# Attention epilogue by blocks over 17 steps, with scores 29 units ahead of the values

### What is the reference?

```python
scores = einsum('bqd,bkd->bqk', Q, K) * scale
h = h + einsum('bqk,bkd->bqd', softmax(scores), V)
x = layernorm(h)                         # eps 1e-5
probs = softmax(x @ gate_w + gate_b)     # 8 experts
idx, prb = argmax(probs), max(probs)
pos = (cumsum(one_hot(idx), axis=0) * one_hot(idx)).sum(-1) - 1   # slot in the expert, capacity limited
# ... then two matmuls per expert over its slots, and h + y * prb
```

### What was edited?

Scores run 29 units ahead of the values instead of 25 (31 score slots instead of 27), subtraction 7 instead of 4, exponent 5 instead of 3, the high part 3 instead of 2, the low part 2 instead of 1; the ring of high and low parts keeps its 4 places. The epilogue's class value, statistics, root, normalisation, transposes and column copies are done after each block of 256 queries (2 tiles) and not after each pair (4 tiles); the two column copies become one that is wider. Routing is cut into two pieces and so are the slots, and the pieces are spread over 17 steps instead of 13. The evacuation's scaling is folded into the sum before the reciprocal. Scaling of the class weight moves to ScalarE. The tokenizer's input buffer now shares memory with the score slots, and the next image's first strips are loaded near the end of the attention and not at its start.

```diff
-LEAD = 25
+LEAD = 29
 SLOTS = LEAD + 2
 RING = 4
 CLS_STEP = 13
-STEPS = TOTAL + LEAD + 14
+STEPS = TOTAL + LEAD + 18
...
-    nc.vector.tensor_tensor(rs, g.ps[:, 0:2, D], w, ALU.add)
+    nc.vector.scalar_tensor_tensor(out=rs, in0=g.ps[:, 0:2, D], scalar=g.sc[:, 5:6], in1=w, op0=ALU.mult, op1=ALU.add)
     dve.drain()
     nc.vector.reciprocal(rs, rs)
-    dve.drain()
-    nc.vector.tensor_tensor(cc, rs, w, ALU.mult)
-    nc.vector.tensor_scalar(rs, rs, g.isc[:, 5:6], None, ALU.mult)
     dve.drain()
     for u in range(2):
         t = j % 2 * 2 + u
         nc.vector.scalar_tensor_tensor(out=g.row[:, t, D:2 * D], in0=g.ps[:, u, 0:D], scalar=g.rs[:, t:t + 1],
                                        in1=g.hb[:, t], op0=ALU.mult, op1=ALU.add)
+    nc.vector.tensor_tensor(g.ck_c[:, half], rs, w, ALU.mult)
     dve.drain().then_inc(s.freed, 1)
...
+def ep_class_value(nc, g, s, dve, j):
+
+    for t in range(j % 2 * 2, j % 2 * 2 + 2):
+        nc.vector.scalar_tensor_tensor(out=g.row[:, t, D:2 * D], in0=g.c_v[:], scalar=g.ck_c[:, t:t + 1],
+                                       in1=g.row[:, t, D:2 * D], op0=ALU.mult, op1=ALU.add)
     dve.drain().then_inc(s.o, 1)
...
+def ep_sums(nc, g, s, dve, k):
+
+    np_, tiles = rows_at(k)
+    for t in tiles:
+        nc.vector.bn_stats(g.st[0:np_, t], g.row[0:np_, t, D:2 * D])
+    dve.drain()
+
+
+def ep_stats(nc, g, s, dve, k):
+
+    np_, tiles = rows_at(k)
+    for t in tiles:
+        nc.vector.bn_aggr(g.mv[0:np_, t], g.st[0:np_, t])
+    dve.drain()
+    at = slice(tiles[0], tiles[-1] + 1)
+    nc.vector.tensor_scalar(g.var[0:np_, at], g.mv[0:np_, at, 1], EPS, None, ALU.add)
     dve.drain().then_inc(s.var2, 1)
...
+def ep_norm(nc, g, s, dve, k):
+    np_, tiles = rows_at(k)
+    dve.wait_ge(s.rstd2, k + 1)
+    for t in tiles:
         nc.vector.tensor_scalar(g.row[0:np_, t, 0:D], g.row[0:np_, t, D:2 * D], g.mv[0:np_, t, 0:1],
                                 g.rstd[0:np_, t:t + 1], ALU.subtract, ALU.mult)
     dve.drain().then_inc(s.z, 1)
...
+def ep_turn(nc, g, s, pe, k):
+
+    np_, tiles = rows_at(k)
+    pe.wait_ge(s.z, k + 1)
+    for c in range(DC):
+        for u, t in enumerate(tiles):
+            mm = nc.tensor.transpose(g.ps[:, MISC, (2 * c + u) * P:(2 * c + u) * P + np_],
+                                     g.row[0:np_, t, c * P:(c + 1) * P], g.ident[0:np_, 0:np_])
...
     dve.drain()
+
+
+def ep_choose(nc, g, s, dve, n, np_, nt):
...
+    dve.drain().then_inc(s.counted, 1)
+
+
+def ep_numbers(nc, g, s, dve, n, np_, nt):
...
+def rows_at(k):
+
+    return (1, range(1)) if k == 0 else (P, range((k - 1) % 2 * 2, (k - 1) % 2 * 2 + 2))
+
+
+def ended(t, after):
 
     if t - after == CLS_STEP:
         return 0
     j = valued(t, after)
-    return j // 2 + 1 if j is not None and j % 2 else None
+    return None if j is None else j + 1
+
+
+def closed(t, after):
+
+    k = ended(t, after)
+    return None if k is None or k % 2 else k // 2
...
-            if b + 1 < B:
-                for k in range(2):
-                    load_strip(g, a, sp, b + 1, k, k, s.early)
...
+            else:
+
+                sp.wait_ge(s.p_lo2, TOTAL // SLOTS * SLOTS + 4)
+                for k in range(2):
+                    load_strip(g, a, sp, b + 1, k, k, s.early)
...
-                if closed(t, 2) is not None:
-                    ep_pool_root(nc, g, s, pool, closed(t, 2), *size(closed(t, 2)))
-                if 0 <= t - LEAD + 1 < TOTAL:
-                    low(t - LEAD + 1)
+                if 0 <= t - LEAD + 2 < TOTAL:
+                    low(t - LEAD + 2)
+                k = ended(t, 4)
+                if k is not None:
+                    ep_pool_root(nc, g, s, pool, k)
                 n = closed(t, 6)
                 if n is not None and n < NQB:
                     bias(n + 1)
-                n = closed(t, 13)
+                n = closed(t, 17)
                 if n is not None:
                     ep_pool_table(nc, g, s, pool, n, size(n)[1])
...
+                if 0 <= t - LEAD + 5 < TOTAL:
+                    weights(t - LEAD + 5)
                 if 0 <= t - LEAD + 3 < TOTAL:
-                    weights(t - LEAD + 3)
-                if 0 <= t - LEAD + 2 < TOTAL:
-                    high(t - LEAD + 2)
+                    high(t - LEAD + 3)
...
-                for c in range(DC):
-                    n = closed(t, 4 + 2 * c)
-                    if n is not None:
-                        ep_columns(nc, g, s, act, n, c, *size(n))
-                n = closed(t, 9)
+                    nc.scalar.activation(g.ck_e[:], g.ck_d[:], ACT.Exp, scale=g.score[:])
+                    act.drain()
+                    nc.scalar.activation(g.ck_w[:, j % 2], g.ck_e[:], ACT.Copy, scale=g.sc[:, 5:6])\
+                        .then_inc(s.ck_exp, 1)
+                k = ended(t, 8)
+                if k is not None:
+                    ep_columns(nc, g, s, act, k)
+                n = closed(t, 11)
                 if n is not None:
...
-                if 0 <= t - LEAD + 4 < TOTAL:
-                    subtract(t - LEAD + 4)
+                if 0 <= t - LEAD + 7 < TOTAL:
+                    subtract(t - LEAD + 7)
...
-                n = closed(t, 1)
-                if n is not None:
-                    ep_class_value(nc, g, s, dve, n, *size(n))
-                    ep_stats(nc, g, s, dve, n, *size(n))
-                n = closed(t, 3)
-                if n is not None:
-                    ep_norm(nc, g, s, dve, n, *size(n))
-                n = closed(t, 8)
+                j = valued(t, 2)
+                if j is not None:
+                    ep_class_value(nc, g, s, dve, j)
+                k = ended(t, 2)
+                if k is not None:
+                    ep_sums(nc, g, s, dve, k)
+                k = ended(t, 3)
+                if k is not None:
+                    ep_stats(nc, g, s, dve, k)
+                k = ended(t, 5)
+                if k is not None:
+                    ep_norm(nc, g, s, dve, k)
+                n = closed(t, 10)
                 if n is not None:
                     ep_centre(nc, g, s, dve, n, *size(n))
-                n = closed(t, 10)
+                n = closed(t, 12)
                 if n is not None:
                     ep_route(nc, g, s, dve, n, *size(n))
-                n = closed(t, 12)
+                n = closed(t, 13)
+                if n is not None:
+                    ep_choose(nc, g, s, dve, n, *size(n))
+                n = closed(t, 15)
                 if n is not None:
                     ep_slots(nc, g, s, dve, n, *size(n))
+                n = closed(t, 16)
+                if n is not None:
+                    ep_numbers(nc, g, s, dve, n, *size(n))
...
-                for c in range(DC):
-                    n = closed(t, 3 + 2 * c)
-                    if n is not None:
-                        pe.wait_ge(*free)
-                        ep_turn(nc, g, s, pe, n, c, *size(n))
-                        free = (s.z_t, n * DC + c + 1)
-                n = closed(t, 7)
+                k = ended(t, 7)
+                if k is not None:
+                    pe.wait_ge(*free)
+                    ep_turn(nc, g, s, pe, k)
+                    free = (s.z_t, k + 1)
+                n = closed(t, 9)
                 if n is not None:
                     ep_logits(nc, g, s, pe, n, *size(n))
                     free = (s.l_sub, n + 1)
-                n = closed(t, 11)
+                n = closed(t, 14)
                 if n is not None:
                     pe.wait_ge(*free)
                     ep_prefix(nc, g, s, pe, n, *size(n))
-                    free = (s.slots, n + 1)
+                    free = (s.counted, n + 1)
...
-    g.x_in = kept.take([P, 2, DC, QB], F32)
 
     strips = Arena(g.arena, kept.at)
+    g.x_in = strips.take([P, 2, DC, QB], F32)
```

More of the change, by code:

```diff
@@ L698, in ep_class_row @@
     dve.drain().then_inc(s.freed, 1)
+    dve.sem_inc(s.o, 1)
 def ep_evacuate(nc, g, s, dve, j):
     n, half = j // 2 + 1, slice(j % 2 * 2, j % 2 * 2 + 2)
-    w, rs, cc = g.ck_w[:, j % 2], g.rs[:, half], g.ck_c[:, half]
+    w, rs = g.ck_w[:, j % 2], g.rs[:, half]
     dve.wait_ge(s.pv, (j + 1) * UNITS)
@@ L721, in ep_evacuate, with ep_pool_root @@
                                        in1=g.hb[:, t], op0=ALU.mult, op1=ALU.add)
+    nc.vector.tensor_tensor(g.ck_c[:, half], rs, w, ALU.mult)
     dve.drain().then_inc(s.freed, 1)
[L725 to L729, removed]
-    dve.drain().then_inc(s.o, 1)
-def ep_stats(nc, g, s, dve, n, np_, nt):
-    stats(nc, dve, g, g.row[:, :, D:2 * D], nt, np_)
-    dve.drain().then_inc(s.var2, 1)
[L738 to L745, removed]
+def ep_class_value(nc, g, s, dve, j):
+    for t in range(j % 2 * 2, j % 2 * 2 + 2):
+        nc.vector.scalar_tensor_tensor(out=g.row[:, t, D:2 * D], in0=g.c_v[:], scalar=g.ck_c[:, t:t + 1],
+                                       in1=g.row[:, t, D:2 * D], op0=ALU.mult, op1=ALU.add)
+    dve.drain().then_inc(s.o, 1)
+def ep_sums(nc, g, s, dve, k):
```

(59 more changed lines are left out.)

### What did one profiled run look like?

The page is one execution under the profiler, slowest core; times in us unless marked ns, Lnnn a source line. Parts: engine busy times, 40 slices in busy tenths (PEclk is TensorE's granted clock), DMA queues, the critical chain, the costliest instruction groups (busy, mean ns, idle before and its releaser), DMA issues. The chain is left out here.

```text
span 2733.7 us, 49913 instructions
## 1 busy us (share of the span) xinstructions
PE 2331.1 (85%) x18646; PEld 1825.9 (67%) x18646; DVE 1700.9 (62%) x3327; ACT 1425.3 (52%) x2410; POOL 1067.5 (39%) x995
## 2 busy tenths in 40 slices
PE   3889999998989984879999899899984788888986
PEld 1446887887878863446888788787873455555654
DVE  4882666566566562893665656666563577777765
ACT  2344655555556552445555555555552555555553
POOL 0242344444444452243344444444443244444442
PEclk9999999999999997999999999999996899999998
DMA  2000000010010011100000100100021233333220
GB/s 82 31 31 24 1 18 20 28 32 17 17 32 17 17 32 52 42 31 9 9 17 17 32 17 17 32 26 20 19 61 39 76 85 85 95 88 95 76 50 20
DMA packets 87758, 103.08 MB, mean 38 GB/s; under 512 B 30733, under 2 KB 65814, under 8 KB 87532
## 3 DMA queue, kind: packets, MB, share of 16 engines
q1 hardware_dynamic: 71980, 69.66, 8.6%
q0 software_dynamic: 13376, 30.34, 4.1%
q10 hardware_dynamic: 2176, 0.01, 0.0%
HBM read 59.14 MB, written 45.21 MB: 38 GB/s over the span
## 5 line engine op out<-in xcount | busy, mean ns | idle before, releaser
L681 PE MATMUL ps<-arena 128*128 128x256 f16 (+4 forms) x3136 | 899.2, 287 | 79.0 <-DVE arena L1552 40.6
L682 PE MATMUL ps<-arena 128*128 128x256 f16 (+4 forms) x3136 | 898.7, 287 | 0.0
L683 PE MATMUL ps<-arena 128*128 128x256 f16 (+4 forms) x3136 | 897.3, 286 | 0.0
L943 POOL TENSOR_TENSOR arena<-arena 128x512 f16<-128x512 f32 x512 | 557.4, 1094 | 725.4 <-ACT arena L984 718.2
L1122 PE MATMUL ps<-arena 128*128 128x257 f16 x2048 | 570.1, 278 | 102.0 <-POOL arena L943 93.6
L973 ACT ACTIVATE arena<-ps 128x512 f32<-128x512 f32 x512 | 305.9, 598 | 642.0 <-PE ps L683 641.7
L1030 DVE TENSOR_TENSOR arena<-ps,arena 128x512 f32<-128x512 f32 x480 | 330.8, 689 | 485.8 <-ACT arena L973 485.0
L1124 PE MATMUL ps<-arena 128*128 128x257 f16 x2048 | 567.7, 277 | 0.0
L1123 PE MATMUL ps<-arena 128*128 128x256 f16 x2048 | 567.1, 277 | 0.0
L681 PEld LDWEIGHTS ps<-arena 128*128 128x128 f16 (+1 forms) x3136 | 310.0, 99 | 184.6 <-issue 70.1
L978 ACT ACTIVATE arena<-arena,score 128x512 f32<-128x512 f32 x512 | 365.5, 714 | 46.1 <-DVE arena L1018 46.1
(11 more groups left out here) (234 smaller groups left out, 2555.1 us busy)
## 6 DMA issues: line engine op xcount, KB each, us to landing
token_rows<-arena SPq DMA_DIRECT2D x16, 1026.0 KB
arena<-in_L_ffn_w SPq DMA_DIRECT2D x16, 1024.0 KB, 14.9
arena<-in_xT SPq DMA_DIRECT2D x16, 512.0 KB, 4.1
residual_rows<-arena SPq DMA_DIRECT2D x16, 512.0 KB, 2.9
arena<-residual_rows SPq DMA_DIRECT2D x16, 512.0 KB, 4.4
out_tokens<-arena SPq DMA_DIRECT2D x16, 512.0 KB
arena<-token_rows,arena POOLq DMA_INDIRECT x88, 4.1
out_tokens<-arena POOLq DMA_INDIRECT x88
```

The source lines that it names most:

```text
L681: nc.tensor.matmul(out, x_hi, y_hi, start=start and i == 0, stop=False)
L682: nc.tensor.matmul(out, x_hi, y_lo, start=False, stop=False)
L683: last = nc.tensor.matmul(out, x_lo, y_hi, start=False, stop=stop and i == len(parts) - 1)
L943: pool.tensor_tensor(g.pl[:, v % RING], kept(v), g.ph[:, v % RING], ALU.subtract).then_inc(s.p_lo2, 1)
```

### What were the times without the change?

| what | value |
|---|---|
| time of the runs, median | 2733.95 us |
| profiled execution: own time / span | 2735.38 / 2733.7 us |
| TensorE matmul busy | 2331.1 us, 85% |
| VectorE busy | 1700.9 us, 62% |
| ScalarE busy | 1425.3 us, 52% |
| GpSimd busy | 1067.5 us, 39% |
| mean granted TensorE clock | 0.948 |
| attention of the two images, roughly | 270 to 1050 us and 1265 to 2080 us |

### What happened to the run time?

Change in run time: -4.9%.

The kernel takes 2600.69 us, the median of four runs (2595.30 to 2601.39), against 2733.76 us before: a ratio of 0.9508, with a 95% interval of 0.9492 to 0.9523, or 133 us less.

A forecast was written before the change was run, and what follows sets the result against it. TensorE was taken to set the pace, with two holes per pair of query blocks. Removing 85 us of value idle, 25 us of clock loss and 5 us of last epilogues gave 2734 - 115 = 2619 us, between 2588 and 2672.

The forecast's parts named there:

- TensorE sets the pace outside the holes: Steady attention: a slice with nothing holding TensorE up is full, 6.25 us with 60 matmuls; a step of 24 takes 2.5 us.
- the burst delays the low part: Both holes per pair: epilogue and table work delays subtraction through low part; the value idles 93.6 us for the low part.
- four table issues would fit: Slot table on GpSimd: with seven steps of slack for subtraction and two for the low part, four 0.99 us issues fit.
- The sum: Whole kernel: 85 us value idle, 25 us clock and 5 us last epilogues make 115 us, from 2734 to 2619 us.
- The value's idle time: Value matmul in the attention: of 102.0 us idle, 85 should go; the rest stays at the ends.
- The clock: Slices around the second hole: 1.7 us lost for each of some 15 pairs, 25 us, should go with the hole.
- The last epilogues: End of each image: losing the scaling and half the tile work saves about 2.5 us, 5 us for both.
- The strongest way to the other side: Row store after step 13: at 18 us, TensorE waits 8 us in 16 pairs, 2747 us; chance of slower 0.06.

### Why was the prediction right on the time, and wrong on what held the hole?

The forecast was 2619 us, a gain of 115 us, with a range of 2588 to 2672 us; the kernel takes 2600.69 us, a gain of 133 us.

**Main cause.** In the kernel before, TensorE stood still twice in each pair of blocks: 3.2 us where the epilogue begins, and 3.0 us where GpSimd issues the slot table, with a lowered clock behind. Behind the first hole lay two waits: the value waited for GpSimd's low part, which queued behind a root that waited 6.3 us for VectorE, and the transposes waited for a normalisation that stood on VectorE in the very same step. Behind the second lay one: the low part queued behind four table issues. In the old kernel the evacuation, the class value and the statistics of four tiles all stood in one step ahead of that root. The change spreads them over three steps in pieces of two tiles, puts the root behind the low part of its step, and sets the transposes two steps behind the normalisation, and so removes both waits. In the kernel before, one more step of distance for subtraction, exponent, high and low part alone gained 16 us, letting the transposes read the rows before their normalisation, so that they don't wait for it, alone 0 us, both together 112 of the 133 us. And in the kernel after, setting the normalisation back into the transposes' step alone cost 34 us.

**That TensorE sets the pace outside the holes** held. Six pairs of image 0 take 544.56 us, TensorE is busy for 536.48 of them at granted clock 1.00; before, six pairs with the same matmuls took 593.67 us. Only the step was read too short: work that is done once in a step starts 2.63 us apart on VectorE, ScalarE and GpSimd, not 2.5 us; a slice's count of 60 matmuls includes those that lie across its borders.

**That the burst delays the low part "by more than the four steps to the value can hold"** is the step that failed. It put the hole down to too little distance, since the trace named only the low part. One more step of distance alone did what it should for the low part, whose wait fell from 93.6 to 12.5 us, and nearly closed the hole at the slot table. But the hole at the start of the epilogue grew from 3.21 to 4.43 us, now in front of the transposes, whose wait rose from 23.2 to 82.0 us, and so the kernel gained only 16 us. The spread epilogue with the old distances gained 119 us. The row of the transposes was there to be read, but small, because TensorE came to them late already from its wait for the low part.

**That four table issues would fit** held: the hole at the slot table is gone. Distance was one way to that, and not the only one. With the four issues one to a step and the root behind its low part, in the kernel before, the low part's wait fell from 93.6 to 2.2 us, and 46 us came.

**The sum.** The value's idle time was to fall by 85 of 102.0 us; it fell by 73.7, to 28.3, as a new wait for the evacuation took its place. The clock was put at 25 us; the busy time of the same matmuls fell by 39.2 us, or 2.5 us a pair in image 0 and not the 1.7 us read off the clock of the two slices at the slot table. What the other 0.8 us are was not separated. The last epilogues were put at 5 us for both images; in image 0 the stretch from the last low part to the last table issue went from 30.0 to 25.8 us, 4.2 us where 2.5 was said. But the whole stretch from the seventh load of residual rows to the next image shrank by 18.4 us, of which one more pair is 8.2 us. These terms are of one execution each, which differ by 140.4 us, 8.9 of it in the experts, which the change leaves alone. In the remaining 131.5 us are 73.7 us of idle time at the value, 40.1 us of matmul time and 17.7 us of idle time elsewhere, 11.8 of them in front of the transposes. The sum had 85, 25 and 5: the first term was too large by 11 us, the other two too small by 15 and 13 us, and that the errors of its terms offset each other in part is luck.

**The strongest way to the other side** was the store of the rows, started later, holding the next evacuation. It exists, but small. In the last pair of an image VectorE waits for it, 2.06 us in image 0 and 3.70 us in image 1, and TensorE then stands 5.24 and 6.89 us. In the other pairs the store is not what is waited for: VectorE comes from the piece with the slot numbers straight to the evacuation, and TensorE stands 1.28 us, in two of them 1.64 us. The wait in the last pair of image 0, on VectorE and on TensorE:

```profile
953.74 0.22 DVE L712 SCALAR_TENSOR_TENSOR rs<-ps,sc,ck_w 128x2 f32<-128x2 f32 x1 [2.06 <-DMA token_rows<-arena]
```
```profile
955.39 0.37 PE L1182 MATMUL ps<-arena 128*128 128x257 f16 x1 [5.24 <-DVEq L721]
```

**What stays open.** Which part of the spreading carries its 119 us (thinner pieces, the root's place, the two steps between normalisation and transposes) was separated only as far as told above. The 21 us between the 112 us with both waits taken away and the 133 us of the change were not separated either. Moving the slot numbers away from the evacuation was not tried.

### What carries over to other kernels?

When engines run a common step loop in order, put a consumer in a later step than its producer. Here the normalisation in the transposes' step cost 34 us with all the other distances in place; two steps between them removed the wait, and one step was not tried. A list of waits names only the wait that ended last: before blaming a hole on it, follow the producer's piece on every engine and ask who would wait next. When taking away one wait gains little, take away the two together before calling the theory wrong.

### What did the runs show of the hardware?

VectorE's pieces stretch when GpSimd's low parts run next to them. The normalisation of one tile (VectorE, 128x256, SBUF to SBUF) had a median of 409 ns in the kernel before and 901 ns with one more step of distance alone, where four low parts run on GpSimd in a row beside it. First the kernel before and then that one; min, median and max in ns:

```profile
L746 DVE TENSOR_SCALAR arena<-arena,mv,rstd x66: 400/409/1178, 269.8 to 2085.3; 128x256 f32<-128x256 f32 x64, 1x256 f32<-1x256 f32 x2
```
```profile
L746 DVE TENSOR_SCALAR arena<-arena,mv,rstd x66: 400/901/1179, 271.7 to 2078.6; 128x256 f32<-128x256 f32 x64, 1x256 f32<-1x256 f32 x2
```

Its four tiles then take 3.42 us instead of 2.65 us, so the added distance lengthened the very piece that the transposes wait for, 4.4 us in a pair. So it is with small pieces: the copy of 128x4 token numbers has a median of 159 ns before and 1007 ns after, and the scaling of 128x2 elements in the evacuation of before has a median of 1067 ns, though it takes 221 ns at its shortest. The Trainium skill, page "SBUF — State Buffer", section "SBUF: two separate sides", says that VectorE, for operations in a two-port mode or with two inputs in SBUF, and GpSimd share a pair of ports as "an exclusive lock, not a bandwidth split", held for the whole instruction. The trace agrees in size: a low part takes 1.10 us, and these pieces grow by 0.5 to 0.9 us, less than one low part. No run here took the low parts away to show the cause by itself.

Short holes cost no clock here, and longer ones not always. After holes of 1.28 us the granted clock stays at 1.00, while at the hole of 3.03 us at the slot table it is 0.88 in that slice of 6.25 us and 0.85 in the next, so part of the time at 1.2 GHz and not 2.4, and the first value matmul behind the hole takes 0.40 us. The other hole of before, 3.21 us at the epilogue, shows 1.00 and a value matmul of 0.28 us. When that hole was 3.77 us long, with GpSimd's order alone changed, the slice behind it showed 0.73, and when it was 4.43 us long, with one more step of distance alone, the slice that holds it showed 0.85 and the next 0.87. So the length of a hole does not settle it: 3.21 us went without loss and 3.03 us did not. The Trainium skill, page "TensorE: Matmul & The Clock Gate", Part 1, says that the gate knows just two states, 1.2 GHz when idle and 2.4 GHz when busy; a slice between them agrees with that, as a mixture.
